# Attention scores in three banks each, read in units of 1024 and 512 columns, with another order on TensorE

**Trace summary.** The page is one execution under the profiler, slowest core; times in us unless marked ns, Lnnn a source line. Parts: engine busy times, 40 slices in busy tenths (PEclk is TensorE's granted clock), DMA queues, the critical chain, the costliest instruction groups (busy, mean ns, idle before and its releaser), DMA issues. The chain is left out here.

```text
span 1832.7 us, 34502 instructions
## 1 busy us (share of the span) xinstructions
PE 1621.4 (88%) x8576; PEld 908.0 (50%) x8577; DVE 1309.0 (71%) x3101; ACT 1157.7 (63%) x2266; POOL 676.8 (37%) x983
## 2 busy tenths in 40 slices
PE   1899999999999999999859999999778884699996
PEld 1333444433444443433347777777545553466664
DVE  2899988888888888888245666666636764366665
ACT  1487888888888888888536666666426664243432
POOL 2224233333332333322232333333324777244444
PEclk8799999999999999999779999999889995799998
DMA  4233323232322232221020000000030112222120
GB/s 109 73 111 88 87 84 90 67 91 72 90 73 87 82 91 66 81 60 42 7 70 1 1 1 0 0 0 0 1 96 4 49 46 86 79 61 60 56 58 17
DMA packets 84444, 102.46 MB, mean 56 GB/s; under 512 B 15995, under 2 KB 49537, under 8 KB 84368
## 3 DMA queue, kind: packets, MB, share of 16 engines
q1 hardware_dynamic: 78992, 88.89, 17.1%
q0 software_dynamic: 5376, 12.66, 2.0%
HBM read 61.44 MB, written 35.33 MB: 53 GB/s over the span
## 5 line engine op out<-in xcount | busy, mean ns | idle before, releaser
L666 ACT ACTIVATE EX<-PS 128x512 f32<-128x512 f32 x1024 | 588.1, 600 | 160.4 <-PE PS L567 137.3
L810 DVE TENSOR_REDUCE bmax<-PS 128x16 f32<-128x1024 f32 x512 | 619.2, 1215 | 97.7 <-PE PS L554 95.5
L567 PE MATMUL PS<-QR,KR 35*128 35x512 f32 x1024 | 441.5, 480 | 13.0 <-ACT EX L666 13.0
L554 PE MATMUL PS<-KR,QR 33*128 33x512 f32 x1024 | 368.6, 457 | 24.5 <-DMA KR<-k_scr 19.0
L567 PEld LDWEIGHTS PS<-QR,KR 35*128 35x128 f32 x1024 | 178.6, 185 | 352.4 <-ACT EX L666 311.6
L577 PE MATMUL PS<-EX,VS 128*9 128x512 f32 x2048 | 272.4, 604 | 1.8 <-ACT EX L666 1.2
L752 POOL TENSOR_TENSOR m_diff<-m_prev,m_all 128x16 f32<-128x16 f32 x64 | 14.4, 224 | 414.6 <-DVE m_all L822 414.6
L554 PEld LDWEIGHTS PS<-KR,QR 33*128 33x128 f32 x1024 | 144.9, 189 | 32.8 <-issue 20.7
L1016 PE MATMUL PS<-pA,wb 128*128 128x512 f32 x640 | 157.6, 402 | 0.0
L1016 PEld LDWEIGHTS PS<-pA,wb 128*128 128x128 f32 x640 | 120.7, 192 | 27.7
L1845 ACT ACTIVATE g<-PS 128x512 f32<-128x512 f32 x72 | 43.0, 598 | 142.4 <-PE PS L1805 142.4
(11 more groups left out here) (226 smaller groups left out, 2786.6 us busy)
## 6 DMA issues: line engine op xcount, KB each, us to landing
QR<-q_scr SPq DMA_DIRECT2D x256, 64.0 KB, 2.4
KR<-k_scr SPq DMA_DIRECT2D x256, 64.0 KB, 2.3
k_scr<-partsB SPq DMA_DIRECT2D x42, 256.0 KB, 2.9
rows<-row_scr SPq DMA_DIRECT2D x72, 129.0 KB, 2.2
q_scr<-partsB SPq DMA_DIRECT2D x28, 256.0 KB, 3.0
X<-in_L_attn_x SPq DMA_DIRECT2D x16, 256.0 KB, 3.0
X<-x SPq DMA_DIRECT2D x16, 256.0 KB, 2.4
xB<-in_L_attn_x SPq DMA_DIRECT2D x14, 256.0 KB, 3.3
```

The costliest lines, as they stand in the source:

```text
L554: mm = pe.matmul(PS[:, 2 * (pair % 2) + n % 2, :], QR[rows, i, h // 2, t * P:(t + 1) * P], KR[rows, i, h // 2, :], start=True, stop=True)
L567: pe.matmul(PS[:, 4 + n % 2, :], KR[rows, j, h // 2, kt * P:(kt + 1) * P], QR[rows, j, h // 2, :], start=True, stop=True).then_inc(st_done, 1)
L666: act.activation(EX[:, kt % 2, h, :], PS[:, 4 + n % 2, :], ACT.Exp, scale=SCALE).then_inc(ex_set, 1)
L810: dve.tensor_reduce(rows[:, 2 * v:2 * v + 2, t, :], PS[:, 2 * (u % 2):2 * (u % 2) + 2, :].rearrange("p h (b k) -> p h b k", k=BLK), AX_X, ...
```

**Starting point.**

| | before |
|---|---|
| median of three runs | 1840.66 us |
| profiled execution's own time | 1834.63 us |
| its span | 1832.7 us |
| TensorE matmul, busy | 1621.4 us (88%) |
| VectorE, busy | 1309.0 us (71%) |
| ScalarE, busy | 1157.7 us (63%) |
| in 320 to 540 us: TensorE, VectorE, ScalarE busy | 215.00, 193.86, 183.19 of 220 us |
| granted TensorE clock in 320 to 540 us | 1.00 |

**Computes.**

```python
def body(carry, kv):
    out, m, l = carry
    K_blk, V_blk = kv                                   # 64 keys
    scores = jnp.einsum('bhqd,bhkd->bhqk', Q, K_blk) * SCALE
    m_new = jnp.maximum(m, scores.max(axis=-1, keepdims=True))
    corr = jnp.exp(m - m_new)
    exp_scores = jnp.exp(scores - m_new)
    chunk_sum = exp_scores.sum(axis=-1, keepdims=True)
    l_new = chunk_sum * corr + chunk_sum
    out_new = out * corr + jnp.einsum('bhqk,bhkd->bhqd', exp_scores, V_blk)
    return ((out_new, m_new, l_new), None)
x = x + layernorm(attention(layernorm(x)) @ out_w.T + out_b)
```

**Change tried.** Scores and transposed scores get three banks each, used in turn. The 16 tiles of a group are read in 11 units: {0, 1}, {2}, {3, 4}, {5}, {6, 7}, {8}, {9, 10}, {11}, {12, 13}, {14}, {15}. A bank is free again when the unit that holds its last tile has been read. The order on TensorE is another, and bank 7's work stands right behind the value product in it; ScalarE's other jobs move to other places between its exponentials.

```diff
+        TG = NT * HG
+        RING3 = 3
+        def bank_of(i, n):
+            return (n + i % 2) % RING3
+        def unit_of(n):
+            return 2 * (n // RING3) + (n % RING3 == RING3 - 1)
+        UNITS = unit_of(TG - 1) + 1
+        def tiles_of(u):
+            return [n for n in range(TG) if unit_of(n) == u]
+        def units_before(i, g, n):
+            if n >= RING3:
+                return g * UNITS + unit_of(n - RING3) + 1
+            last = max(k for k in range(TG) if bank_of(i + 1, k) == bank_of(i, n))
+            return (g - 1) * UNITS + unit_of(last) + 1 if some(g) else 0
...
 # TensorE
-                    if n % 2 == 0 and some(g * 8 + pair - 1):
-                        pe.wait_ge(pair_max, g * 8 + pair - 1)
+                    if some(units_before(i, g, n)):
+                        pe.wait_ge(unit_max, units_before(i, g, n))
-                    mm = pe.matmul(PS[:, 2 * (pair % 2) + n % 2, :], QR[rows, i, h // 2, t * P:(t + 1) * P],
+                    mm = pe.matmul(PS[:, bank_of(i, n), :], QR[rows, i, h // 2, t * P:(t + 1) * P],
                                    KR[rows, i, h // 2, :], start=True, stop=True)
-                    if n % 2 == 1:
-                        mm.then_inc(pair_done, 1)
+                    if n == tiles_of(unit_of(n))[-1]:
+                        mm.then_inc(unit_done, 1)
...
-                    if some(g * 16 + n - 1):
-                        pe.wait_ge(ex_set, g * 16 + n - 1)
-                    pe.matmul(PS[:, 4 + n % 2, :], KR[rows, j, h // 2, kt * P:(kt + 1) * P], QR[rows, j, h // 2, :],
+                    if some(units_before(j, g, n)):
+                        pe.wait_ge(ex_set, units_before(j, g, n))
+                    pe.matmul(PS[:, RING3 + bank_of(j, n), :], KR[rows, j, h // 2, kt * P:(kt + 1) * P], QR[rows, j, h // 2, :],
                               start=True, stop=True).then_inc(st_done, 1)
...
 # value product
-                    pe.wait_ge(ex_set, g * 16 + 4 * kt + 4)
+                    pe.wait_ge(ex_set, g * UNITS + unit_of(HG * kt + HG - 1) + 1)
...
-                ORDER = "TssTvTssT"
+                ORDER = "sTsTvmsTsT"
...
+                            elif what == "m":
+                                bank7(b, i, g, q)
...
-                        bank7(b, i, g, q)
...
 # ScalarE
-                    act.activation(EX[:, kt % 2, h, :], PS[:, 4 + n % 2, :], ACT.Exp,
+                    act.activation(EX[:, slot:slot + len(ns), :], PS[:, bank:bank + len(ns), :], ACT.Exp,
                                    scale=SCALE).then_inc(ex_set, 1)
...
                 def step(b, i, g, has):
-                    for n in range(NT * HG):
+                    if not (isinstance(g, int) and g == 0):
+                        take(*behind(b, i, 1), g - 1, 3)
+                    for u in range(UNITS):
                         if has(2):
-                            exps(g - 2, n)
-                        if n == 0 and not (isinstance(g, int) and g == 0):
-                            take(*behind(b, i, 1), g - 1, 3)
-                        if n == 3 and has(3):
+                            exps((i - 2) % NG, g - 2, u)
+                        n = tiles_of(u)[-1]
+                        if n == 1 and has(3):
                             copy_out(g - 3)
-                        if n == 4:
+                        if n == 1:
                             take(b, i, g, 0)
+                        if n == 5:
+                            take(b, i, g, 1)
+                        if n == 8 and has(1):
+                            correction((i - 1) % NG, g - 1)
                         if n == 8:
-                            take(b, i, g, 1)
-                        if n == 9 and has(1):
-                            correction((i - 1) % NG, g - 1)
-                        if n == 12:
                             take(b, i, g, 2)
...
 # VectorE
+                def unit_reduce(i, g, u):
+                    ns = tiles_of(u)
+                    bank = bank_of(i, ns[0])
+                    dve.wait_ge(unit_done, g * UNITS + u + 1)
+                    dve.tensor_reduce(bmax[:, i % 2, ns[0]:ns[-1] + 1, :],
+                                      PS[:, bank:bank + len(ns), :].rearrange("p h (b k) -> p h b k", k=BLK),
+                                      AX_X, ALU.max).then_inc(unit_max, 1)
...
-                    for u in range(8):
+                    for unit in range(UNITS):
                         if has(0):
-                            pair_reduce(i, g, u)
+                            unit_reduce(i, g, unit)
+                        u = {0: 0, 1: 1, 3: 2, 4: 3}.get(unit)
```

More of the change, by code:

```diff
@@ L329, in block_kernel @@
         p2 = ExitStack()
-        EX = sb("EX", [P, 2, HG, S], F32, p2)
+        EX = sb("EX", [P, 2 * HG, S], F32, p2)
         OT = sb("OT", [P, S], F32, p2)
@@ L367, in block_kernel @@
         vs_set = sem("vs_set")
-        pair_done = sem("pair_done")
-        pair_max = sem("pair_max")
+        unit_done = sem("unit_done")
+        unit_max = sem("unit_max")
         st_done = sem("st_done")
@@ L543, in _, with score @@
                 pe.wait_ge(w3_in, 32)
-                def score_half(b, i, g, n):
+                def score(b, i, g, n):
                     t, h = n // HG, n % HG
-                    pair = n // 2
                     if n == 0:
                         pe.wait_ge(load_in[i], (b + 1) * (PART_LOADS * 16))
-                    if n % 2 == 0 and some(g * 8 + pair - 1):
-                        pe.wait_ge(pair_max, g * 8 + pair - 1)
+                    if some(units_before(i, g, n)):
+                        pe.wait_ge(unit_max, units_before(i, g, n))
                     rows = slice(HALF * (h % 2), HALF * (h % 2) + SROWS)
-                    mm = pe.matmul(PS[:, 2 * (pair % 2) + n % 2, :], QR[rows, i, h // 2, t * P:(t + 1) * P],
+                    mm = pe.matmul(PS[:, bank_of(i, n), :], QR[rows, i, h // 2, t * P:(t + 1) * P],
                                    KR[rows, i, h // 2, :], start=True, stop=True)
-                    if n % 2 == 1:
-                        mm.then_inc(pair_done, 1)
+                    if n == tiles_of(unit_of(n))[-1]:
+                        mm.then_inc(unit_done, 1)
                 def score_T(j, g, n):
@@ L577, in pv @@
                         mm = pe.matmul(PS[32 * h:32 * h + HD + 1, 6, :], VS[:, j, kt, h, :],
-                                       EX[:, kt % 2, h, :], start=(kt == 0), stop=(kt == NT - 1))
+                                       EX[:, kt % 2 * HG + head_T(h), :], start=(kt == 0), stop=(kt == NT - 1))
                     mm.then_inc(pv_done, 1)
@@ L644, in step @@
                                 if has(0):
-                                    score_half(b, i, g, n_half)
+                                    score(b, i, g, n_half)
                                 n_half += 1
@@ L659, in _, with exps @@
             def _(act):
[L660 to L664, removed]
+                def exps(j, g, u):
+                    ns = tiles_of(u)
+                    kt, slot, bank = ns[-1] // HG, ns[0] % (2 * HG), RING3 + bank_of(j, ns[0])
+                    act.wait_ge(st_done, g * TG + ns[-1] + 1)
+                    if any(n % HG == 0 for n in ns) and some(g * 4 + kt - 1):
                         act.wait_ge(pv_done, g * 4 + kt - 1)
-                    act.activation(EX[:, kt % 2, h, :], PS[:, 4 + n % 2, :], ACT.Exp,
+                    act.activation(EX[:, slot:slot + len(ns), :], PS[:, bank:bank + len(ns), :], ACT.Exp,
                                    scale=SCALE).then_inc(ex_set, 1)
@@ L753, in maxima @@
                     part = lambda j: m_part[:, s, :, j, :].rearrange("q a (p t) -> q a p t", t=NT)
-                    whole = m_all[:].rearrange("q (p a t) -> q a p t", a=2, t=NT)
+                    whole = m_all[:].rearrange("q (t p a) -> q a p t", a=2, t=NT)
                     pool.tensor_copy(part(0), whole).then_inc(m_steps, 1)
@@ L803, in _ @@
                 dve.wait_ge(w3_in, 32)
[L805 to L812, removed]
+                def unit_reduce(i, g, u):
+                    ns = tiles_of(u)
+                    bank = bank_of(i, ns[0])
[3 more added lines that the diff above has]
+                                      AX_X, ALU.max).then_inc(unit_max, 1)
                 def previous_max(i, g):
-                    dve.wait_ge(pair_max, g * 8 + 8)
+                    dve.wait_ge(unit_max, (g + 1) * UNITS)
                     if some(g):
@@ L835, in denominators @@
                     dve.wait_ge(corr_set, G + 1)
-                    sums = OTT[:].rearrange("p (k d) -> p k d", d=32)[:, :, HD].rearrange("p (t h) -> p h t", t=NT)
-                    dve.scalar_tensor_tensor(den[:].rearrange("p (h t) -> p h t", t=NT),
-                                             corr[:, i, :].rearrange("p (h t) -> p h t", t=NT), 1.0, sums,
+                    sums = OTT[:].rearrange("p (k d) -> p k d", d=32)[:, :, HD]
```

(3 more changed lines are left out.)

**Estimate beforehand.** TensorE's fixed order and its bank waits were taken to bound attention: 13.0 + 3.0 of new waits - 1.9 of old waits and restarts = 14.1 us a group, 70 us more over 64 groups: 1908 us, range 1825 to 1975.

**Outcome.** The edit cost 21.7% of the run time.

| | before | after |
|---|---|---|
| median, ten runs each | 1839.88 us | 2276.23 us (2228.59 to 2316.02) |
| ratio, with its 95% interval | | 1.2172 [1.207, 1.2274] |
| profiled execution, own time | 1834.63 us | 2223.46 us |
| its span | 1832.7 us | 2221.5 us |
| one attention group, mean of the 63 distances between two copies of a group's maxima row on ScalarE | 13.05 us | 19.05 us |

The account below looks back on a forecast made before the run.

Parts of the forecast that it names:

- No engine is full inside a group: Inside an attention group of 13.0 us, TensorE's fixed order and the banks it waits for set the pace.
- Reads of two tiles and of one: ScalarE's two-tile exponential 1.03 us, saving 0.85 us a group; VectorE's one-tile reductions 0.65 to 0.70, adding 0.3 to 0.5.
- The new waits: Units add waits in TensorE's order, some 2.5 us a group, and ScalarE's copies queued ahead of exponentials about 0.5.
- Tiles 9 and 12: Tile 9 needs unit {6, 7} and tile 12 needs {9, 10}; TensorE waits 0.7 us at each.
- the value product of the second quarter: It needs the exponential shared by tiles 3 and 4, so it waits about 0.7 us.
- the one behind tile 15: The product behind tile 15, like every other group's tile 1, waits 0.25 to 0.6 us.
- Restarts saved by four score pairs in a row: On TensorE, a possible further 0.2 us of restart saved per quarter, counted as 0.8 us a group.
- old waits gone: The change removes TensorE's wait for an exponential between score matmuls, put at 0.27 us, 1.1 us a group.
- the clock was taken as given: The forecast sum for an attention group has no term for a change in TensorE's clock.

**Why the prediction had the direction and missed the size.**

The forecast was 1908 us with a range up to 1975; it took 2276 us. The main cause: TensorE, whose order is fixed, stands waiting for banks for about 3 us more in each of the 64 attention groups, and with those gaps its granted clock, 0.99 over the attention before, falls to 0.76, which costs about 3 us a group again. A group takes 19.05 us, not 13.05: TensorE's idle time grew from 0.44 to 3.53 us a group, and its busy time, for the same matmuls, from 12.6 to 15.5 us. Both halves are measured. With matmuls of zeros put into two of the gaps, the clock over the attention was 0.95, a group at full clock took 16.0 us, and the kernel took 2060.82 us. The zeros cost nothing there: the three groups that ran at full clock without them took the same time with them, to 0.04 us.

- **No engine is full inside a group; TensorE's order and the banks set the pace.** That held at full clock. VectorE and ScalarE do about the same work per group after as before, 11 to 13 and 10 us.
- **Reads of two tiles and of one cost 1.03 us on ScalarE and 0.65 to 0.70 on VectorE.** They took 1.027 and 0.683 us.
- **The new waits, 3.0 us a group.** Tiles 9 and 12 were named, and TensorE waits exactly there. The size was wrong: 0.7 us each was worked out from ScalarE's read, while VectorE's read of 1.22 us is the one that ends last, and the waits are 1.08 us. With VectorE's reads cut to half of their columns a group at full clock took 14.9 us. Other waits were put too high: the value product of the second quarter, forecast at 0.7 us, waited 0.31 us in the group looked at, and the one behind tile 15 not at all. The sum came out near the forecast all the same, partly by luck: TensorE's idle time grew by 3.1 us a group.
- **A term left out: bank 7.** Its work moved from the end of a quarter to right behind the value product, and there it waits for VectorE to free the bank, 1.27 us in one group of four, the one in which VectorE adds the bias. I did not count it.
- **Restarts saved by four score pairs in a row, 0.8 us a group, and old waits gone, 1.1 us.** Little of either is seen, and this made the sum at full clock too small: a group takes 16.0 us there, not 14.1. In the kernel before, TensorE was idle for only 0.44 us a group in all. In the three late groups that ran at full clock after the change it was busy for 11.35 us on average, against 11.55 us in the same groups before. (Ends of matmuls are modelled in the profile, so a short wait may hide in the busy time; no run measured the two terms alone.)
- **The step that failed most: the clock was taken as given.** The profile of the kernel before showed 1.00, and the sum used durations at full clock throughout. It fell to 0.76, which costs 3 us of the 6 a group. The half clock makes the value product 1.87 us in place of 1.05. At half clock TensorE itself is the limit: with the units kept and the old order back, a group took 22.3 us with TensorE busy for 93% of it, against 15.4 us at full clock. The Trainium skill says in "TensorE: Matmul & The Clock Gate", section "A second HAM failure mode: psum-queue depth-cycling", that in another kernel frequent short idle times between groups of matmuls, as PSUM banks are cycled, make the clock go to and fro between its two levels. The trace agrees: in stretches of 4 us around 618 us the granted clock is 1.00, then 0.76 across the fall, then 0.50, and over the group from 642.8 us on it is back at 0.90.

Which half of the change is to blame? Either is enough. With the new order alone on the old banks and reads the kernel took 2277.9 us; with the units and banks alone and the old order 2342.84 us, and 2203.28 us once ScalarE's copy of the value product stood one unit earlier. At full clock the three take 15.7 (a single group), 15.4 and 14.8 us a group, so each alone makes a group 1.8 to 2.6 us longer, and neither cures the other. With all reads at one tile, the order and the banks as changed, it took 2070.32 us: bundling is part of it, not all. What is left open is how the 3 us of waits divide among the places; bank 7's place was not tried alone. It is also open which gaps bring the clock down, as their sum does not foretell it: with the new order alone TensorE was idle for 1.4 of 15.7 us in the one group at full clock, less than with the zeros (1.9 of 16.0 us), and yet the clock over the attention was 0.69, against 0.95.

**What to carry to other kernels.**

Where one engine issues in a fixed order and waits for others in a ring, put between the write of a bank and the next write into it at least the time of the read, of the slowest reader and of the whole unit read at once; four writes in a row on three banks, read two at a time, leave one slot. Price every new gap on TensorE twice: once as a wait, and once for the clock, by asking what a group would take at half clock. A profile that shows 1.00 all along says that this schedule holds the clock, not that one with more gaps will.

**What the hardware did that was not expected.**

After the first 100 us, no gap of TensorE in the attention was longer than 1.53 us, and the clock fell all the same. Before the fall at 618 us TensorE had stood idle for 1.27 us, then twice for 0.31 us. The stretches around it, in 4 us slices (length, busy us of PE first, then the granted clock at the third place from the end):

```profile
608.00:612.00 4.00, 3.67 (x26) 1.95 (x26) 2.43 (x4) 2.02 (x4) 1.76 (x3) 1.00 0.13 44
612.00:616.00 4.00, 2.41 (x18) 0.98 (x18) 3.05 (x6) 2.37 (x5) 0.89 (x4) 1.00 0.35 97
616.00:620.00 4.00, 3.38 (x17) 0.79 (x17) 3.64 (x13) 2.42 (x4) 0.00 (x0) 0.76 0.12 34
620.00:624.00 4.00, 3.11 (x13) 1.32 (x16) 2.06 (x4) 1.87 (x4) 3.47 (x5) 0.50 0.02 4
```

Nor does a busy TensorE come back to full clock at once: with the old order and the units, with ScalarE's copy one unit earlier, ten groups ran at half clock one behind another, although TensorE was busy for 21.3 of 22.3 us in the one looked at. And more work made the kernel faster: 512 matmuls of zeros, and 2060.82 us in place of 2276.23.
